# Rotary score terms of two batches: copied into every head's rows, or added once a bank by a matmul of their own

## What was changed

For batches 0 and 1 the rotary rows are no longer copied to the heads. Their rows in the head operands are set to zero once, by GpSimd (`clear_stack`), and each bank of scores gets one more matmul of 512 columns, whose operands are the rotary rows themselves, repeated over the heads of the bank by a stride of zero. Batches 2 and 3 still use the copies. The rotary rows get a buffer for each batch. The head's own rows are moved in two halves of 8 heads, four DMAs each, and a `max_group` waits only for its half. The rest of the input `x` is loaded after the second part of the attention weights has landed. All orders are new, with 36 filler matmuls in five places where there were 12 in two.

```diff
-KEEP_WARM = [4, 8]
+KEEP_WARM = [4, 8, 8, 8, 8]
 PE_ORDER = """
-    keep_warm:0:0 down_project:0:0@0 project_qk:0:0@1 project_rope:0:0@2 project_rope:0:1@3 down_project:1:0@4
-    project_rope:1:0@5 project_rope:1:1@6 project_qk:1:0@0 down_project:2:0@1 project_rope:2:0@2 max_group:0:0@3
...
+    keep_warm:0:0 keep_warm:0:1 down_project:0:0@0 keep_warm:0:2 project_rope:0:0@1 project_rope:0:1@2
+    project_qk:0:0@3 keep_warm:0:3 down_project:1:0@4 project_rope:1:0@5 keep_warm:0:4 down_project:2:0@6
+    project_rope:1:1@0 project_qk:1:0@1 project_rope:2:0@2 project_v:0:0@3 project_rope:2:1@4 max_group:0:0@5
...
-        rope_rows = sb("rope_rows", [ROPE_ROWS, 2, 2, T], F16)
+        rope_rows = sb("rope_rows", [ROPE_ROWS, NB, 2, T], F16)
...
+        common = [n for n in range(NB) if not {("spread_rope", n, 0), ("spread_by_dma", n, 0)} & (
+            set(made) | {word[:3] for word in steps_of(SP_ORDER)})]
...
+            def clear_stack(n, j):
+                rows = stacks[0:ROPE_ROWS, n].rearrange("p h s t -> p (h s t)").bitcast(F32)
+                engine.memset(rows, 0.0).then_inc(signal("clear_stack", n, j), 1)
...
             def max_group(n, g):
-                if g == 0:
-                    for part in (HI, LO):
-                        pe.wait_ge(st_heads[n][part], HEADS_STACKED)
-                if g % (N_GROUPS // SPREADS) == 0:
-                    spread_done(pe, n, g // (N_GROUPS // SPREADS))
+                half, later = divmod(g, N_GROUPS // 2)
+                if not later:
+                    pe.wait_ge(st_heads[n][half], HEADS_STACKED)
+                    if n not in common:
+                        spread_done(pe, n, half)
+                    elif g == 0:
+                        pe.wait_ge(*done("clear_stack", n, 0))
+                        for side in range(2):
+                            pe.wait_ge(*done("low_rope", n, side))
...
+                if n in common:
+                    pe.matmul(scores[:, :, :], rope_rows[:, n, 0, t * P:keys],
+                              rope_rows[:, n, 1, 0:keys].unsqueeze(1).to_broadcast([ROPE_ROWS, nh, keys]),
+                              start=False, stop=False, skip_group_check=True)
...
             def score_group(n, g):
+                if n in common:
+                    pe.matmul(bank.rearrange("p (h q) -> p h q", h=heads), rope_rows[:, n, 1, kt * P:(kt + 1) * P],
+                              rope_rows[:, n, 0, kt * P:T].unsqueeze(1).to_broadcast([ROPE_ROWS, heads, width]),
+                              start=True, stop=False, skip_group_check=True)
...
+            sp.wait_ge(ld_attn[1], 16)
             sp.dma_start(xT_in[:, 1:NB], x_turned[1:NB].rearrange("b d t -> d b t")).then_inc(ld_x[1], 16)
```

More of the change, by code:

```diff
@@ L87 @@
[L87 to L96, removed]
@@ new lines @@
+    max_group:0:1@0 max_group:0:2@6 down_project:3:0@1 max_group:0:3@2 project_qk:2:0@4 max_group:0:4@5
+    max_group:0:5@0 max_group:0:6@6 max_group:0:7@2 max_group:0:8@3 transpose_max:0:0@5 max_group:0:9@0
+    max_group:0:10@1 max_group:0:11@6 project_rope:3:0@2 project_v:1:0@5 project_rope:3:1@3 max_group:1:0@0
+    max_group:1:1@2 score_group:0:0@5 score_group:0:1@4 max_group:1:2@1 project_qk:3:0@6 transpose_max:0:1@5
+    score_group:0:2@0 score_group:0:3@2 max_group:1:3@4 max_group:1:4@3 score_group:0:4@0 max_group:1:5@1
@@ new lines @@
+    max_group:1:6@5 score_group:0:5@2 max_group:1:7@4 max_group:1:8@0 score_group:0:6@3 score_group:0:7@1
+    score_group:0:8@5 max_group:1:9@2 max_group:1:10@3 max_group:1:11@4 max_group:2:0@1 score_group:0:9@0
+    max_group:2:1@2 score_group:0:10@5 score_group:0:11@3 transpose_max:1:0@0 max_group:2:2@4 project_v:2:0@1
+    max_group:2:3@5 max_group:2:4@2 values_step:0:0 values_step:0:1 values_step:0:2 values_step:0:3
+    values_step:0:4 values_step:0:5 values_step:0:6 values_step:0:7 score_group:1:0@0 score_group:1:1@3
@@ new lines @@
+    transpose_av:0:0@4 score_group:1:2@5 max_group:2:5@6 score_group:1:3@2 score_group:1:4@0 max_group:2:6@3
+    score_group:1:5@5 score_group:1:6@1 transpose_attn:0:0@4 score_group:1:7@2 max_group:2:7@6 max_group:2:8@0
+    max_group:2:9@3 project_out:0:0@4 score_group:1:8@5 max_group:2:10@6 score_group:1:9@1 score_group:1:10@4
+    max_group:2:11@2 score_group:1:11@5 values_step:1:0 values_step:1:1 values_step:1:2 values_step:1:3
+    values_step:1:4 values_step:1:5 transpose_x1:0:0@1 max_group:3:0@0 max_group:3:1@3 project_v:3:0@6 up:0:0@1
@@ new lines @@
+    router:0:0@4 max_group:3:2@2 up:0:1@5 values_step:1:6 values_step:1:7 transpose_max:2:0@0 up:0:2@3 up:0:3@1
+    max_group:3:3@5 transpose_av:1:0@2 up:0:4@4 up:0:5@0 up:0:6@6 max_group:3:4@3 up:0:7@1 transpose_attn:1:0@4
+    down:0:0@2 score_group:2:0@0 max_group:3:5@6 down:0:1@5 project_out:1:0@3 score_group:2:1@1 down:0:2@4
+    score_group:2:2@2 max_group:3:6@0 score_group:2:3@6 score_group:2:4@3 down:0:3@1 score_group:2:5@2
+    max_group:3:7@6 score_group:2:6@0 max_group:3:8@3 score_group:2:7@2 values_step:2:0 values_step:2:1
@@ new lines @@
+    values_step:2:2 values_step:2:3 score_group:2:8@0 score_group:2:9@6 max_group:3:9@2 max_group:3:10@5
+    transpose_x1:1:0@4 up:0:8@0 score_group:2:10@3 max_group:3:11@6 score_group:2:11@2 up:1:0@4 router:1:0@3
+    values_step:2:4 values_step:2:5 values_step:2:6 values_step:2:7 transpose_max:3:0@5 up:1:1@2 up:1:2@3
+    transpose_av:2:0@6 up:1:3@0 up:1:4@1 down:0:4@4 down:0:5@2 up:1:5@3 transpose_attn:2:0@0 down:0:6@6 up:1:6@1
+    up:1:7@4 down:0:7@5 project_out:2:0@3 score_group:3:0@2 score_group:3:1@1 up:1:8@0 down:0:8@6
@@ new lines @@
+    score_group:3:2@4 down:1:0@3 score_group:3:3@2 score_group:3:4@5 down:1:1@1 down:1:2@6 score_group:3:5@4
+    score_group:3:6@3 score_group:3:7@2 score_group:3:8@5 down:1:3@1 values_step:3:0 values_step:3:1
+    transpose_x1:2:0@4 score_group:3:9@6 score_group:3:10@3 values_step:3:2 values_step:3:3 down:1:4@2
+    score_group:3:11@4 router:2:0@5 down:1:5@6 down:1:6@3 up:2:0@5 values_step:3:4 values_step:3:5
+    values_step:3:6 values_step:3:7 up:2:1@4 transpose_av:3:0@1 up:2:2@0 up:2:3@2 up:2:4@5 down:1:7@6 down:1:8@3
@@ L119 @@
+    transpose_attn:3:0@4 up:2:5@0 down:2:0@1 project_out:3:0@2 up:2:6@6 down:2:1@3 up:2:7@4 down:2:2@5 up:2:8@2
+    down:2:3@0 down:2:4@6 transpose_x1:3:0@1 down:2:5@3 down:2:6@4 router:3:0@5 up:3:0@1 up:3:1@2 up:3:2@0
+    up:3:3@6 down:2:7@1 down:2:8@3 up:3:4@2 down:3:0@4 up:3:5@5 down:3:1@0 up:3:6@1 down:3:2@3 down:3:3@6
+    up:3:7@2 down:3:4@4 up:3:8@5 down:3:5@0 down:3:6@1 down:3:7@3 down_tile:3:0@6 down_tile:3:1@2
 """
 ACT_ORDER = """
-    attn_hi:0:0 copy_xT:0:0 attn_hi:0:1 copy_ckv:0:0 attn_hi:0:2 copy_hi_qk:0:0 copy_xT:1:0 load_ones:0:0
@@ L142 @@
-    round_hidden:3:3 gelu:3:4 round_hidden:3:4 gelu:3:5 round_hidden:3:5 gelu:3:6 round_hidden:3:6 gelu:3:7
-    norm2:0:0 norm2:1:0 gelu:3:8 norm2:2:0 norm_tile:3:0 norm_tile:3:1
+    attn_hi:0:0 copy_xT:0:0 attn_hi:0:1 attn_hi:0:2 copy_ckv:0:0 load_up:0:0 load_ones:0:0 copy_xT:1:0
+    copy_hi_qk:0:0 attn_hi:0:3 copy_xT:2:0 copy_ckv:1:0 copy_xT:3:0 round_rope:0:0 load_up:0:1 copy_ckv:2:0
+    copy_hi_qk:1:0 up_hi:0:0 round_rope:1:0 copy_ckv:3:0 up_hi:0:1 place_values:0:0 copy_hi_qk:2:0 copy_max:0:0
@@ new lines @@
+    up_scaled:0:0 load_up:0:2 round_rope:2:0 place_values:1:0 exp_group:0:0 up_scaled:0:1 load_down:0:0
+    exp_group:0:1 exp_group:0:2 copy_max:0:1 exp_group:0:3 exp_group:0:4 up_hi:0:2 copy_hi_qk:3:0 exp_group:0:5
+    load_down:0:1 round_rope:3:0 exp_group:0:6 exp_group:0:7 down_hi:0:0 exp_group:0:8 exp_group:0:9
+    exp_group:0:10 copy_max:1:0 down_hi:0:1 up_scaled:0:2 exp_group:0:11 copy_av:0:0 load_tokens:0:0
+    exp_group:1:0 exp_group:1:1 load_down:0:2 exp_group:1:2 place_values:2:0 exp_group:1:3 exp_group:1:4
@@ new lines @@
+    copy_attnT:0:0 exp_group:1:5 exp_group:1:6 exp_group:1:7 exp_group:1:8 exp_group:1:9 norm1:0:0 down_hi:0:2
+    copy_hi_x1:0:0 exp_group:1:10 exp_group:1:11 gelu:0:0 gelu:0:1 copy_av:1:0 copy_max:2:0 place_values:3:0
+    gelu:0:2 gelu:0:3 gelu:0:4 gelu:0:5 gelu:0:6 copy_attnT:1:0 gelu:0:7 exp_group:2:0 gap_tangent:0:0
+    exp_group:2:1 exp_group:2:2 exp_group:2:3 exp_group:2:4 exp_group:2:5 exp_group:2:6 exp_group:2:7 norm1:1:0
+    exp_group:2:8 exp_group:2:9 copy_hi_x1:1:0 exp_group:2:10 exp_group:2:11 gelu:0:8 copy_av:2:0 gelu:1:0
@@ new lines @@
+    gap_tangent:1:0 gelu:1:1 gelu:1:2 gelu:1:3 copy_max:3:0 round_hidden:1:3 gelu:1:4 round_hidden:1:4
+    copy_attnT:2:0 gelu:1:5 round_hidden:1:5 gelu:1:6 round_hidden:1:6 gelu:1:7 exp_group:3:0 exp_group:3:1
+    exp_group:3:2 exp_group:3:3 exp_group:3:4 norm1:2:0 exp_group:3:5 exp_group:3:6 round_hidden:1:7
+    exp_group:3:7 copy_hi_x1:2:0 exp_group:3:8 exp_group:3:9 exp_group:3:10 exp_group:3:11 gelu:1:8 gelu:2:0
+    gap_tangent:2:0 copy_av:3:0 round_hidden:1:8 round_hidden:2:0 gelu:2:1 gelu:2:2 round_hidden:2:1 gelu:2:3
@@ new lines @@
+    round_hidden:2:2 copy_attnT:3:0 round_hidden:2:3 gelu:2:4 round_hidden:2:4 gelu:2:5 gelu:2:6
```

(104 more changed lines are left out.)

90 lines of the change are left out of this document (2 added, 88 removed).

## What the kernel has to compute

```python
B, T = (32, 256);  D_MODEL, D_C, D_R, NH = (128, 128, 32, 16);  HD = 8
c_kv   = x @ W_kv_down
k_rope = rotary(c_kv @ W_k_rope);  q_rope = rotary(x @ W_q_rope)      # one for all heads
k = (c_kv @ W_k_up).reshape(B, T, NH, HD); v = ...; q = ...
scores = einsum('bqhd,bkhd->bhqk', q, k)
scores = scores + einsum('bqr,bkr->bqk', q_rope, k_rope)[:, None]     # the same for every head
w = softmax(where(causal, -inf, scores / sqrt(HD + D_R)))
x = layernorm(x + einsum('bhqk,bkhd->bqhd', w, v).reshape(B, T, D_MODEL) @ W_o)
x = layernorm(x + gelu(x @ W1) @ W2 + moe(x))                         # 8 experts, the best 2 weighted
```

## Baseline

| | before |
|---|---|
| time, median of 3 | 142.15 us (141.98 to 142.77) |
| the profiled execution | 142.8 us, span 141.1 us on its slowest core |
| TensorE busy (matmuls) | 122.9 us, 87% |
| VectorE busy | 111.0 us, 79% |
| ScalarE busy | 96.7 us, 69% |
| GpSimd busy | 78.8 us, 56% |

### One profiled run, no edit

How to read it: one execution, slowest core, us unless ns; L and a number is a source line. 1 busy time by engine, 2 the same in 40 slices (tenths; PEclk the granted TensorE clock), 3 DMA queues, 4 the chain that set the end, 5 groups by cost and what they waited for, 6 DMA issues and landing times.

```text
span 141.1 us, 3783 instructions; the slowest of 8 cores (136.6 to 141.1 us)
## 1 busy us (share of the span) xinstructions
PE 122.9 (87%) x1376; PEld 100.2 (71%) x1376; DVE 111.0 (79%) x297; ACT 96.7 (69%) x190; POOL 78.8 (56%) x116
## 2 busy tenths in 40 slices
PE   6788379957797699999999999999999999599950
PEld 4466257834574576587977899997989998599950
DVE  0448978999879979999864675469996889999981
ACT  3353306159295498888688879797988879779922
POOL 5003993048968086830279200069998898958711
PEclk9999955999999999999999999999999999999998
DMA  5726420282362001200003000000000000000031
GB/s 99 182 84 149 116 78 0 55 254 69 80 184 78 7 5 37 74 5 5 0 5 112 5 0 5 0 7 2 0 5 0 5 0 5 0 2 5 21 91 37
DMA packets 6787, 6.58 MB, mean 47 GB/s; under 512 B 562, under 2 KB 5906, under 8 KB 6770
## 3 DMA queue, kind: packets, MB, share of 16 engines
q1 hardware_dynamic: 4624, 3.35, 9.4%
q10 hardware_dynamic: 2146, 3.00, 7.3%
HBM read 4.18 MB, written 0.52 MB: 33 GB/s over the span
## 4 chain that ended last, share of the span: by engine, by line
PE 71%; DVE 13%; DMA 5%; POOL 3%; issue 3%; ACT 2%; SPq 1%; POOLq 0%; DVEq 0%
PE banks L537 31%; PE banks L718 8%; PE avbank L650 8%; PE banks L631 7%; PE banks L606 7%; PE banks L603 5%; DVE stacks L986 5%; DMA wa_in<-w_attn 4%; DVE neg_max L994 2%; DVE rope_products L977 1%; DMA stacks<-max_rows 1%; POOL probs L913 1%; POOL up_w_lo L380 1%; DVE tokens L1128 1%; PE banks L660 1%
## 5 line engine op out<-in xcount | busy, mean ns | idle before, releaser
L913 POOL TENSOR_SCALAR_AFFINE_SELECT probs<-probs 128x256 f32<-128x256 f32 (+1 forms) x48 | 26.2, 565 | 31.3 <-ACT probs L818 30.6
L994 DVE TENSOR_REDUCE neg_max<-banks 128x2 f32<-128x512 f32 (+1 forms) x48 | 31.1, 683 | 4.1 <-PE banks L606 3.8
L818 ACT ACTIVATE probs<-banks 128x512 f32<-128x512 f32 x48 | 26.5, 602 | 8.1 <-PE banks L631 7.8
L412 POOL TENSOR_TENSOR hidden_parts_lo<-hidden,hidden_parts_hi 128x512 f16<-128x512 f32 x22 | 25.4, 1159 | 4.1 <-ACT hidden_parts_hi L427 3.9
L848 ACT ACTIVATE hidden<-banks 128x512 f32<-128x512 f32 x36 | 21.1, 594 | 3.3 <-PE banks L537 2.7
L537 PE MATMUL banks<-x1T_hi,up_w_hi 128*128 128x256 f16 x72 | 19.7, 273 | 1.4 <-DVE tokens L1128 1.4
L603 PE MATMUL banks<-causal,ident_bf 128*128 128x256 bf16 (+1 forms) x48 | 16.0, 333 | 5.2 <-DVE stacks L986 5.2
L537 PE MATMUL banks<-x1T_hi,up_w_lo 128*128 128x256 f16 x72 | 19.6, 273 | 0.0
L537 PE MATMUL banks<-x1T_lo,up_w_hi 128*128 128x256 f16 x72 | 19.6, 272 | 0.0
L606 PE MATMUL banks<-stacks 120*128 120x256 f16 (+1 forms) x128 | 19.4, 260 | 0.0
L631 PE MATMUL banks<-stacks 122*128 122x128 f16 (+1 forms) x128 | 15.7, 246 | 1.6 <-issue 1.0
(11 more groups left out here) (123 smaller groups left out, 278.5 us busy)
## 6 DMA issues: line engine op xcount, KB each, us to landing
up_in<-w_up ACTq DMA_DIRECT2D x3, 384.0 KB, 3.5
down_in<-w_down ACTq DMA_DIRECT2D x3, 384.0 KB, 3.3
stacks<-qk SPq DMA_DIRECT2D x8, 128.0 KB
stacks<-qk SPq DMA_DIRECT2D x8, 64.0 KB
tokens<-x ACTq DMA_DIRECT2D x1, 512.0 KB, 4.6
xT_in<-x_turned SPq DMA_DIRECT2D x1, 384.0 KB, 6.4
out<-tokens SPq DMA_DIRECT2D x3, 128.0 KB, 1.8
wa_in<-w_attn SPq DMA_DIRECT2D x1, 192.0 KB, 5.7
```

The source lines that it names most:

```text
L412: engine.tensor_tensor(hidden_parts[LO][:, at, :], hidden[:, e, :], hidden_parts[HI][:, at, :], ALU.subtract).then_inc(signal("low_hidden" ...
L818: act.activation(probs[:, g, :], bank_of["score_group", n, g], ACT.Exp, scale=SCORE_SCALE).then_inc(signal("exp_group", n, g), 1)
L913: pool.affine_select(out=block_of, in_=block_of, compare_op=ALU.is_ge, fill=0.0, base=0, pattern=[[0, heads], [1, P]], channel_multiplier= ...
L994: dve.tensor_reduce(neg_max[:, n, t, h0:h0 + nh], bank_of["max_group", n, g].rearrange("p (h k) -> p h k", h=nh), AX_X, ALU.max, negate=Tr ...
```

## A guess before measuring

TensorE was taken to bound the kernel. The terms 9 + 2.5 - 8.4 - 2.5 = +0.6 us on the slowest core, with 1.5 us for VectorE's relief and a better low-clock end, left about 1 us gained: 141.2 us, range 138.3 to 144.3.

## Measured

The kernel now needs 0.74% less time.

| | before | changed |
|---|---|---|
| median of 15 runs each | 142.12 us | 141.55 us |
| ratio, with its 95% interval | | 0.9926 [0.9897, 0.9954] |
| the same in a second set, on the chip of the experiments (22 and 12 runs) | 141.75 us | 140.38 us, ratio 0.9917 [0.9875, 0.9958] |

The account below looks back on a forecast made before the run.

Parts of the forecast that it names:

- TensorE bounds the kernel from 50 us on: From 50 to 133 us TensorE is busy for 81.55 of 83 us, and the change takes nothing from that stretch.
- The added matmuls cost 10.6 us of TensorE: 48 matmuls at 0.22 us cost 10.6 us, 9 counted; 8.4 us idle between 15 and 50 us gained, some 2.5 us remain.
- With the copies goes the hold ahead of the first maxima: Four copies of rotary rows, about 7 us of VectorE, go, and with them TensorE's hold ahead of the first maxima.
- About 2.5 us of the low clock to gain: From 15 to 25 us, at granted clock 0.66: 2.5 us gained if earlier, denser work and fillers hold the clock up.
- VectorE's relief between 25 and 50 us and a better end of the low clock, 1.5 us: VectorE's relief from 25 to 50 us and a better end of the slowest core's low-clock stretch: 1.5 us gained together.
- About 1 us gained, 141.2 us: Whole kernel: about 1 us gained, 141.2 us; chance of faster by over 0.5% 0.44, within 0.5% 0.22.
- The strongest way to slower: Before 50 us: half the idle time stays, added matmuls paid almost in full, about 144 us; slower by over 0.5%: 0.34.

## Looking back

### Why the prediction came out right, and where its steps missed

Main cause: the kernel's time is that of its slowest core, and before the change some cores of every run lost time at TensorE's lower clock, 1.2 GHz. In the profiled execution of the kernel before this came behind a wait of 3.2 us for VectorE's copies: core 4 was granted 0.50 of the clock from 18 to 24 us. Call a core low whose mean granted clock is below 0.985, and undisturbed otherwise. Before the change 34 of 80 cores were low in one set of runs and 78 of 128 in the other; after it, 1 of 72. The undisturbed cores did not gain: they end at 137.7 us and ended at 137.1. The mean slowest core went from 139.7 to 138.6 us, and that is the gain: its distance from the undisturbed ones shrank by 1.7 us (from 2.6 to 0.9), less the 0.6 us by which those end later.

That it is the clock is shown from both sides. 24 filler matmuls in the old kernel's wait, with nothing else changed, took the low cores from 34 to 7 of 80 and the time to a ratio of 0.9948 [0.9899, 0.9996]. The changed kernel with VectorE's copies back and without the added matmuls had 38 of 72 cores low and a ratio of 0.9963 [0.9924, 1.0003], not clear of no gain, though its undisturbed cores ended earliest, at 136.6 us. With 48 idle matmuls of the same 512 columns added to that kernel only 4 of 96 cores were low; so what keeps the clock up there is the denser work of TensorE (23.89 of 25 us between 25 and 50 us on a core with the idle matmuls, 20.64 on one without them), and TensorE is as busy in the changed kernel (24.00 us).

The size of the gain is less sure than its cause. Without its 24 new fillers the changed kernel had as few low cores (2 of 80) and the same 137.7 us, yet a ratio of 0.9994 [0.9958, 1.003]. That ratio is against the set of the kernel before with fewer low cores (34 of 80), where the mean slowest core stood at 139.0 us and not at 139.7, so how much the change gains depends on how many cores of the old kernel are low.

- *TensorE bounds the kernel from 50 us on, and the change takes nothing from that stretch.* Right: busy for 82.14 of 83 us, 81.55 before.
- *The added matmuls cost 10.6 us of TensorE, 9 after what weight loads hide; 8.4 us of idle time between 15 and 50 us take most of it, and about 2.5 us of idle time remain.* Near: on the profiled slowest core 3.3 us of idle time remain (7.71 of 10 and 24.00 of 25 us busy). A net of 9 + 2.5 - 8.4 = 3.1 us was forecast; the load of 48 such matmuls costs an undisturbed core 2.6 us where VectorE is as busy as before.
- *With the copies goes the hold ahead of the first maxima.* This step failed. The wait for the copies, 3.2 us, went, but another stands in its place: in the changed kernel TensorE still waits 1.8 to 2.8 us there, 2.3 us on the slowest core, by elimination for the DMA of the head's own rows (the rotary rows of the batch were ready 1.8 us before the wait began). The first maxima start at 17.4 to 18.8 us on the eight cores, and started at 16.8 us or later before. They do start earlier where the copies were swapped for the matmuls with all orders of steps left as before (16.3 us on one core), or the new fillers taken out of the changed kernel (16.4 to 17.1 us on seven cores). It was worth nothing that could be measured: without the fillers the undisturbed cores end at the same 137.7 us.
- *About 2.5 us of the low clock to gain.* The mechanism was right, the size too large: 1.7 us on the slowest core. Low cores end 1.4 to 1.9 us behind the others on average (138.4 against 136.9 and 138.8 against 137.1 us in the kernel before, 138.6 against 136.6 with the copies back).
- *VectorE's relief between 25 and 50 us and a better end of the low clock, 1.5 us.* The relief is worth 1.5 us with TensorE's load held equal (139.2 to 137.7 us), but it only pays back part of the 2.6 us that this load costs. A better end of the low clock, beside the term above, is seen in no run. Without the clock the swap is a loss of 1.1 us in the new orders (136.6 to 137.7 us on undisturbed cores). That the sum came out near is in part luck: one of its terms was too large and another counted the clock a second time.
- *About 1 us gained, 141.2 us.* Measured 1.05 us by the ratio and 141.55 us.
- *The strongest way to slower: the added matmuls are paid almost in full, 144 us.* That way exists. The swap of copies for matmuls with the old orders of steps took 146.61 us, and undisturbed cores paid 4.4 us. The new orders, which the prediction did not cost by themselves, won back 3.6 us of it.

Open: which of the new orders did that, and how much of the kept clock is due to the wait ahead of the first maxima, about 1 us shorter than before, and how much to the denser work behind it.

### What to carry to other kernels

Where the slowest of several cores sets the time, read the granted clock and the span of every core before costing the work: cores that differ in span at equal work point to the clock, and a few filler matmuls in the longest wait of TensorE show whether it can be had back (here 34 of 80 low cores became 7 of 80). What work moved to the engine that bounds the kernel costs depends on the orders around it; the same swap of copies for matmuls cost an undisturbed core 4.4 us in the old orders and 1.1 us in the new. Cost a change on undisturbed cores and on disturbed ones apart, since it may lose on the one and win on the other.

### What the runs showed of the hardware

Behind the same wait, some cores lose the clock and others keep it: in the profiled execution of the kernel before, core 4 waited 3.23 us for the copies and was then granted 0.50 of the clock from 18 to 24 us, core 5 waited 3.25 us and stayed at 1.00 (busy us of the engines, then granted clock, DMA share and GB/s; core 4, then core 5):

```profile
18.00:24.00 6.00, 5.37 (x28) 3.97 (x29) 4.56 (x7) 2.21 (x3) 4.45 (x13) 0.50 0.13 40
18.00:24.00 6.00, 5.38 (x53) 4.37 (x51) 5.94 (x11) 2.57 (x4) 2.58 (x4) 1.00 0.14 38
```

The length of the wait does not settle it either: between 15 and 25 us five of eight cores of the kernel before ran below the full clock, behind 3.2 to 3.5 us; one of eight in the changed kernel, behind 2.3 us, where others waited up to 2.8 us and kept it; and, with the swap of copies for matmuls in the old orders of steps, the three cores that had waited 2.3 to 2.8 us, while the five with 1.6 us or less kept it.

The Trainium skill, in "TensorE: Matmul & The Clock Gate", section "HAM oscillation — how this bites in real kernels", says that long enough waits between bursts of matmuls bring TensorE back to half its rate, and that keeping it busy avoids this. By that rule the traces agree on the direction (fillers in the wait: 34 of 80 low cores became 7 of 80), and they show that cores of one run differ.

GpSimd's clearing of 96 rows of 4096 elements took 3.5 us each time in the profiled changed kernel, and the trace puts no other engine's wait down to it.
